# A transformer block on one core: the next step's Q, K and V projections of batch 0 placed behind the query-major scores, modulation chunks moved, the batch loop written out

## The chip, the core and the metric

The kernel runs on one NeuronCore of a Trainium2 chip. The core has five engines that run their own instruction streams and wait for each other by semaphores: TensorE (PE in the profile, its weight loads PEld), VectorE (DVE), ScalarE (ACT), GpSimd (POOL) and SyncE (SP), which here issues all DMAs. The metric is the device time of one execution in microseconds (us); lower is better.

## The reference

The block is computed in float32 for a batch of B = 4 sequences of S = 1024 tokens and C = 512 channels, with 16 heads of 32 channels and an MLP of 2048 channels:

```python
mod = silu(c) @ ada_w.T + ada_b
shift_msa, scale_msa, gate_msa, shift_mlp, scale_mlp, gate_mlp = split(mod, 6)
h = layernorm(x) * (1 + scale_msa) + shift_msa
q, k, v = split_heads(h @ qkv_w.T + qkv_b)
attn = softmax(where(mask, q @ k.T * HD ** -0.5, -1e9)) @ v
x = x + gate_msa * (attn @ proj_w.T + proj_b)
h = layernorm(x) * (1 + scale_mlp) + shift_mlp
x = x + gate_mlp * (gelu(h @ fc1_w.T + fc1_b) @ fc2_w.T + fc2_b)
```

## The kernel before

**Tiling.** The 16 heads are taken in G = 4 groups of HG = 4 heads (128 channels), so there are 16 attention steps n = 4b + g. The MLP of a batch is cut into four parts by hidden channels; part m runs inside attention step n = m + 4. Steps 0 to 3 (batch 0) therefore have no MLP beside them (`m is None`), steps 4 to 15 have one, and the last batch's MLP runs alone at the end. `loops` (L340) calls `step` on each engine: step 0, a hardware loop `Fori` over steps 1 and 2, step 3, then a `Fori` over batches 1 and 2 whose body `batch` (L352) holds four steps, the middle two again in a `Fori`, then batch 3.

**One step.** (a) Q, K and V of the group are projected from `h1`: 16 pieces of one 128x128 weight against 512 columns, each piece two matmul records, four pieces to a half of Q or K (`query_or_key`, L1162) or V (`v_piece`, L1122). VectorE adds the bias and masks padded tokens (`mask_q_or_k`, L932) into `qf`, `kf`; ScalarE makes the rounded halves `q_hi`, `k_hi` (L714, L719), GpSimd the rests `q_lo`, `k_lo` (L577, L581). SyncE copies them with 24 DMAs of 128 KB (`stack_q`, `stack_k`, L391 and L401) into `q_st` and `k_st`, in which a head has its 97 rows beneath each other. V is transposed by TensorE (L1204) and copied to `v_tok`. (b) 32 query units: for each head and each 128 queries, TensorE makes a 128x1024 score (L1319), VectorE its negative maximum (L1008), ScalarE the exponentials for the denominators (L747). The scores go round three PSUM tiles `pair[0..2]`. After some scores TensorE does a filler into the fourth PSUM tile, `tail` (`fillers` L68, `fill` L1286). In steps 0 to 3 these are the eight V pieces of the next step (in `tail`'s second half) and, from step 1, the eight projections of the previous step's attention (L1159, first half), which VectorE adds to `attn_acc` (L924); in later steps eight V pieces and 24 pieces of fc2. (c) 32 key units: scores again, transposed and with the maximum as two further rows (L1333), ScalarE's exponentials `probs` (L756), and the sum with V (`weigh`, L1271, into `tail`). Near the end the first half of Q of the next step is projected (L1166), after the last `weigh` the other half and K; with them the next step begins.

**What sets the order.** Each engine's stream is written out by hand. `probs` lies in the same SBUF region as `qf`, `kf` and their four parts, and `q_st`, `k_st` are read to the end of (c), so (a) of a step comes wholly behind (c) of the one before, but for the half of Q in PSUM. SyncE's queue of batch 0: loads, stacks of Q and K, `w_qkv` of the next step, rows of maxima (L469), denominators (L472), `w_proj`.

**Around batch 0.** The modulation `mod` comes from six weight chunks `ada_w` of 1 MB (`modulate_chunk`, L1066): chunks 0 and 1 before the first norm; 2 to 5 in step 0 between the V transposes and the first score (2 and 5, the gates, as eight wide matmul records each, L1072; 3 and 4 as 64 records of four columns, L1077). Step 3 also normalises batch 1 (`statistics`, `normalize1`, L815 and L820; transposes L1090; results to `h1` on ScalarE and VectorE). In the first step of batches 1 to 3 ScalarE writes eight mask rows into the stacks, one behind each GELU (`mask_row_of_head`, L672).

## Time and profile before

| | us |
|---|---|
| median of 3 runs (lowest, highest) | 2329.59 (2322.93, 2329.64) |
| the profiled execution | 2326.19 |
| its span, first to last instruction | 2324.4 |
| TensorE busy | 2158.1 (93% of the span) |
| ScalarE busy | 1419.8 (61%) |
| VectorE busy | 1177.0 (51%) |
| GpSimd busy | 569.1 (24%) |

The mean granted TensorE clock of the execution is 0.961 of full speed. A record of a matmul shows a modelled end, so a busy TensorE is not one at its peak; at the lower clock the records are longer and the busy share rises. An "issue" in brackets behind a row is idle time in which the engine waited for nothing that the profile shows.

### The profile page before, as it was taken

What the parts mean: (1) busy time and instruction counts of PE and PEld (TensorE: products, weight loads), DVE (VectorE), ACT (ScalarE), POOL (GpSimd) and SP (SyncE); (2) the same over time, 40 slices, a digit from 0 to 9 for tenths busy, and PEclk for the clock granted to TensorE, in tenths of its full rate; (3) what the DMA queues carried; (4) which work ended last, traced back from release to release, by engine and by line L of the source; (5) the groups of instructions that cost most, each with busy time, mean ns of one, the idle gap of its engine ahead of it and who ended that gap; (6) DMA issues with size and microseconds to landing.
All of it is one profiled execution on the core that took longest, in us unless ns stands there. A gap on an engine that the chain in (4) does not pass through costs nothing.

```text
span 2324.4 us, 25988 instructions
## 1 busy us (share of the span) xinstructions
PE 2158.1 (93%) x8800; PEld 1270.9 (55%) x8800; DVE 1177.0 (51%) x1673; ACT 1419.8 (61%) x1997; POOL 569.1 (24%) x427
## 2 busy tenths in 40 slices
PE   7897888899999999989999999999999999998998
PEld 5443334347465565636556474655647465564777
DVE  3617174747254364826627263665726254374224
ACT  3567586867648384857738466676846658376111
POOL 0200100034130312145221121344312130334442
PEclk9888989999999999989999999999999999999999
DMA  8302202032130203135130301416021030403110
GB/s 268 102 11 60 51 28 70 6 98 93 56 91 20 68 24 88 64 95 158 50 86 25 83 26 33 120 43 199 24 71 39 25 85 19 109 24 114 37 54 36
DMA packets 56546, 160.02 MB, mean 69 GB/s; under 512 B 8432, under 2 KB 10992, under 8 KB 51584
## 3 DMA queue, kind: packets, MB, share of 16 engines
q1 hardware_dynamic: 56448, 158.75, 23.8%
q8 instruction: 56, 0.92, 0.2%
q14 instruction: 42, 0.34, 0.0%
HBM read 92.64 MB, written 14.70 MB: 46 GB/s over the span
## 4 chain that ended last, share of the span: by engine, by line
PE 69%; issue 11%; DVE 9%; ACT 8%; POOL 3%; DMA 1%; SPq 0%; ACTq 0%; DVEq 0%; POOLq 0%
PE tail L1136 12%; PE tail L1103 11%; PE tail L1280 10%; PE pair L1333 10%; PE pair L1166 8%; PE pair L1319 7%; DVE neg_max L1008 6%; PE pair L1103 4%; ACT probs L756 3%; ACT pair L747 3%; PE pair L1159 3%; PE tail L1129 2%; DVE attn_acc L924 1%; PE tail L1077 1%; POOL h_lo L546 1%
## 5 line engine op out<-in xcount | busy, mean ns | idle before, releaser
L1008 DVE TENSOR_REDUCE neg_max<-pair 128x1 f32<-128x1024 f32 x512 | 609.8, 1219 | 76.1 <-PE pair L1319 64.9
L747 ACT ACTIVATE pair<-pair,neg_max 128x1024 f32<-128x1024 f32 x512 | 557.4, 1089 | 121.6 <-DVE neg_max L1008 112.2
L756 ACT ACTIVATE probs<-pair 128x1024 f32<-128x1024 f32 x512 | 493.6, 1022 | 89.5 <-PE pair L1333 45.6
L1319 PE MATMUL pair<-k_st,q_st 97*128 97x512 f32 x1024 | 388.4, 464 | 73.4 <-ACT pair L747 47.4
L1333 PE MATMUL pair<-q_st,k_st 99*128 99x512 f32 x1024 | 338.1, 452 | 20.1 <-ACT probs L756 14.3
L1333 PEld LDWEIGHTS pair<-q_st,k_st 99*128 99x128 f32 x1024 | 182.4, 202 | 248.4 <-ACT probs L756 166.9
L1319 PEld LDWEIGHTS pair<-k_st,q_st 97*128 97x128 f32 x1024 | 190.2, 196 | 222.5 <-ACT pair L747 133.4
L1280 PE MATMUL tail<-probs,v_tok 128*32 128x512 f32 x2048 | 278.7, 623 | 0.6 <-ACT probs L756 0.6
L531 POOL TENSOR_TENSOR w_lo<-w_raw,w_hi 128x512 fp32r<-128x512 f32 x112 | 140.0, 1282 | 480.3 <-DVE fc_bias L906 418.5
L1166 PE MATMUL pair<-h,w_qkv 128*128 128x512 f32 x512 | 230.1, 602 | 8.1 <-issue 8.1
L539 POOL TENSOR_TENSOR u_lo<-u_full,u_hi 128x512 fp32r<-128x512 f32 x128 | 167.7, 1315 | 222.0 <-DVE u_hi L912 222.0
L912 DVE CAST u_hi<-u_full 128x512 fp32r<-128x512 f32 x128 | 77.6, 613 | 273.7 <-ACT u_full L665 225.5
L1038 DVE TENSOR_TENSOR attn_ch<-tail,den_bc 128x512 f32<-128x512 f32 x32 | 22.1, 692 | 361.3 <-PE tail L1280 361.0
L665 ACT ACTIVATE u_full<-tail,fc_bias 128x512 f32<-128x512 f32 x96 | 66.1, 688 | 197.5 <-PE tail L1103 196.2
L1166 PEld LDWEIGHTS pair<-h,w_qkv 128*128 128x128 f32 x512 | 95.4, 191 | 142.4 <-issue 132.4
L577 POOL TENSOR_TENSOR q_lo<-qf,q_hi 128x1024 fp32r<-128x1024 f32 x16 | 37.6, 2351 | 492.3 <-ACT q_hi L714 492.3
L1129 PE MATMUL tail<-h,w_qkv 128*128 128x512 f32 x256 | 134.8, 612 | 2.6 <-ACT h L619 1.7
L1103 PE MATMUL tail<-h_hi,w_lo 128*128 128x512 f32 x384 | 110.8, 410 | 7.6 <-ACT h_hi L656 7.6
L929 DVE TENSOR_TENSOR mlp_acc<-tail,mlp_acc 128x512 f32<-128x512 f32 x128 | 87.6, 685 | 52.0 <-PE tail L1136 51.6
L714 ACT ACTIVATE q_hi<-qf 128x1024 fp32r<-128x1024 f32 x16 | 16.9, 1057 | 158.1 <-DVE qf L937 158.1
L1103 PE MATMUL tail<-h_lo,w_hi 128*128 128x512 f32 x384 | 106.9, 400 | 2.0 <-POOL h_lo L546 2.0
L1103 PE MATMUL tail<-h_hi,w_hi 128*128 128x512 f32 x384 | 107.1, 401 | 0.0
(125 smaller groups left out, 2564.8 us busy)
## 6 DMA issues: line engine op xcount, KB each, us to landing
w_raw<-in_wfc SPq DMA_DIRECT2D x16, 1026.0 KB, 5.2
q_st<-q_hi SPq DMA_DIRECT2D x128, 128.0 KB, 2.4
k_st<-k_hi SPq DMA_DIRECT2D x128, 128.0 KB, 2.4
w_raw<-in_wfc SPq DMA_DIRECT2D x16, 1024.0 KB, 4.8
w_qkv<-in_wqkv SPq DMA_DIRECT2D x17, 769.5 KB, 4.3
x_next<-in_x SPq DMA_DIRECT2D x4, 2048.0 KB, 8.6
attn_acc<-in_x SPq DMA_DIRECT2D x4, 2048.0 KB, 9.8
mlp_acc<-in_fc_b SPq DMA_DIRECT2D x4, 2048.0 KB, 16.9
```

What stands on the lines that cost most here:

```text
L531: done = nc.gpsimd.tensor_tensor(lo[:, cols], w_raw[:, cols], hi[:, cols].bitcast(F32), ALU.subtract)
L539: nc.gpsimd.tensor_tensor(u_lo[:, j, cols], u_full[:, i % 4, :], u_hi[:, j, cols].bitcast(F32), ALU.subtract).then_inc(u_ready, 1)
L747: nc.scalar.activation(dst[:, :], dst[:, :], ACT.Exp, bias=neg_max[:, t:t + 1], accum_out=den[:, t:t + 1]).then_inc(exp_done, 1)
L756: nc.scalar.activation(probs[:, (kt % 2) * HG + h, :], place(units, "key", j)[:, :], ACT.Exp).then_inc(exp_done, 1)
L1008: nc.vector.tensor_reduce(neg_max[:, t:t + 1], place(units, "score", t)[:, :], AX_X, ALU.max, negate=True).then_inc(neg_max_ready, 1)
L1103: last = nc.tensor.matmul(dst, w[:, (k * JT + j) * P:(k * JT + j + 1) * P], h[:, k, half * N:(half + 1) * N], start=a == 0 and k == 0, sto ...
L1129: last = nc.tensor.matmul(tail[:, place * N:(place + 1) * N], w_qkv[:, (2 * KT + k) * P:(2 * KT + k + 1) * P], h1[:, k, half * N:(half + 1 ...
L1136: last = nc.tensor.matmul(tail[:, half * N:(half + 1) * N], u[:, j, tt * P:(tt + 1) * P], w[:, j * C:(j + 1) * C], start=term == 0 and j = ...
L1166: last = nc.tensor.matmul(pair[place][:, half * N:(half + 1) * N], w_qkv[:, (i * KT + k) * P:(i * KT + k + 1) * P], h1[:, k, half * N:(hal ...
L1280: last = nc.tensor.matmul(tail[h * HD:(h + 1) * HD, half * N:(half + 1) * N], v_tok[:, kt, h * HD:(h + 1) * HD], probs[:, (kt % 2) * HG + ...
L1319: last = nc.tensor.matmul(dst[:, half * N:(half + 1) * N], q_st[0:MAX_ROW, h, qt * P:(qt + 1) * P], k_st[0:MAX_ROW, h, half * N:(half + 1) ...
L1333: last = nc.tensor.matmul(dst[:, half * N:(half + 1) * N], k_st[0:MAX_ROW + 2, h, kt * P:(kt + 1) * P], q_st[0:MAX_ROW + 2, h, half * N:(h ...
```

## The change

Steps 0 to 3 are rewritten; all loops over steps of batch 0 and over batches 1 and 2 are written out (the inner loop of a batch stays a `Fori`).

- In steps 0, 1 and 2 the fillers behind the query units are Q, K and V of the next step (24 pieces, one behind each of the first scores) and, in steps 1 and 2, the eight projections between them, so that every score has one. All go through both halves of `tail`; before the first piece into a half TensorE waits until its last content was read (`free_half`). The half of Q in the key units and the projections between two steps are gone there.
- A second set of stacks, `alt_q` and `alt_k` (in the region of `ada_w` and `h2`), takes the odd steps of batch 0, primed by two DMAs. SyncE issues the stacks of step n + 1 in step n, ahead of the rows of maxima of step n. ScalarE waits for all of them before its first exponential of the key units.
- `q_hi` and `k_hi` of steps 1 to 3 are made by GpSimd, the copy to `v_tok` by ScalarE. V of step 0 comes after its Q and K and uses both halves of `tail`.
- Modulation: chunks 2 and 5 stay before the first score (both into `tail`), chunks 3 and 4 become fillers of step 3 behind every fourth score; their weights are loaded into `mlp_acc`. Loads of batch 0 stand behind the first stacks in SyncE's queue; `w_qkv` of step n + 2 is loaded in step n.
- The statistics of batch 1 are made in step 0, its normalisation in step 1.
- In batches 1 to 3 both mask rows of a head are written behind the first four GELUs, and the variance of the next batch's norm comes before K is masked.

```diff
+def fillers(n, with_mlp):
...
+    elif n == G - 1:
+        slots = [(4 * (c * KT + f), ("ada", 3 + c, f)) for c in range(2) for f in range(KT)]
+        slots += [(t, ("v", half, k)) for half in range(HALVES) for k, t in enumerate(((5, 6, 7, 9), (17, 18, 19, 21))[half])]
+        slots += [(t, ("proj", tt, 0)) for tt, t in enumerate((1, 3, 11, 13, 15, 23, 25, 27))]
     else:
-        slots = [(V_FIRST + 3 * index, piece) for index, piece in enumerate(values)]
-        if with_proj:
-            slots += [(2 * tt + 1 if tt < TT // 2 else 6 * tt - 15, ("proj", tt, 0)) for tt in range(TT)]
+        groups = [(what, half) for what in ("q", "k", "v") for half in range(HALVES)]
+        pieces = []
+        for index, (what, half) in enumerate(groups):
+            pieces += [(what, half, k) for k in range(KT)]
+            if n:
+                pieces.insert(len(pieces) - 2, ("proj", index, 0))
+        if n:
+            pieces += [("proj", tt, 0) for tt in range(len(groups), TT)]
+        slots = list(enumerate(pieces))
...
+def tail_half(n, what, i):
+    if n is None:
+        return i % 2
+    if n == G - 1:
+        return 0 if what == "ada" else 1
+    return (i + 1) % 2 if what == "proj" and i < 6 else i % 2
...
+        def ada(i):
+            return ada_late[:, i - 3] if i in (3, 4) else ada_w[:, {0: 0, 1: 1, 2: 2, 5: 3}[i]]
+        def stacks(n):
+            return (alt_q, alt_k) if isinstance(n, int) and n < G and n % 2 else (q_st, k_st)
...
-            step(0, 0, None, 0)
-            with eng.Fori(1, G - 1) as g:
+            for g in range(G - 1):
...
-            with eng.Fori(1, B - 1) as b:
+            for b in range(1, B - 1):
...
+            def load_wqkv(n):
+                sp.wait_ge(v_ch_ready, HALVES * n)
+                sp.dma_start(w_qkv[:, :], at(wqkv, n % G)).then_inc(wqkv_loaded, 16)
...
+            def lone_step(n, ln1):
+                if n == 0:
+                    stack_q(0)
+                    stack_k(0)
+                    load_wqkv(1)
+                    sp.dma_start(attn_acc[:, :, :], row_block(x, 0)).then_inc(acc_loaded, 16)
+                    sp.wait_ge(norm_t[0], TT)
+                    sp.dma_start(x_next[:, :, :], row_block(x, 1)).then_inc(x_loaded, 16)
+                    for i in (3, 4):
+                        sp.dma_start(ada(i), ada_wt[i]).then_inc(ada_loaded[i], 16)
+                    sp.dma_start(w_proj[:, :], at(wproj, 0)).then_inc(wproj_loaded, 16)
+                    sp.dma_start(w_raw[:, :], at(wfc1, 0)).then_inc(raw_loaded, 16)
+                    sp.wait_ge(ada_done, 4)
+                    sp.wait_ge(mask_rows, 2)
+                    sp.dma_start(alt_k[STACK:STACK + 3, :, :].bitcast(F32), k_st[STACK:STACK + 3, :, :].bitcast(F32)).then_inc(alt_primed, 16)
+                    sp.dma_start(alt_q[MASK_ROW:MASK_ROW + 1, :, :].bitcast(F32), q_st[MASK_ROW:MASK_ROW + 1, :, :].bitcast(F32)).then_inc(alt_primed, 16)
+                    sp.wait_ge(gates_ready, 3)
+                    sp.dma_start(gate_dram, gate_rows[:, :]).then_inc(gates_stored, 16)
+                    sp.dma_start(bias_dram, gate_bias[:, 0:C]).then_inc(gates_stored, 16)
+                    sp.wait_ge(gates_stored, 32)
+                    load_rows(0)
+                if n < G - 1:
+                    stack_q(n + 1)
+                    stack_k(n + 1)
+                else:
+                    sp.wait_ge(k_full_ready, HALVES * (n + 1))
+                    sp.dma_start(mask_u8[:, :], mask[ln1:ln1 + 1].broadcast_to((P, S))).then_inc(mask_loaded, 16)
+                late_rows_and_denominators(n)
+                if n < G - 1:
+                    load_wqkv(n + 2)
+                if n > 0:
+                    load_wproj(n, n)
+                if n == G - 1:
+                    sp.wait_ge(ada_done, 6)
+                    sp.dma_start(mlp_acc[:, :, :], fc2_b.broadcast_to((P, TT, C))).then_inc(mlp_acc_loaded, 16)
             def step(n, g, m, b, ln1=None, ln2=None, fin=None):
+                if m is None:
...
+                if m is not None or known(n, 0):
+                    q_low(n)
+                    if ln2 is not None:
+                        h2_low(ln2, 0)
+                    k_low(n)
+                if m is None and n < G - 1:
+                    pool.wait_ge(q_full_ready, HALVES * (n + 2))
+                    nc.gpsimd.tensor_copy(q_hi[:, :], qf[:, :]).then_inc(q_hi_ready, 1)
+                    q_low(n + 1)
+                    pool.wait_ge(k_full_ready, HALVES * (n + 2))
+                    nc.gpsimd.tensor_copy(k_hi[:, :], kf[:, :]).then_inc(k_hi_ready, 1)
+                    k_low(n + 1)
...
+                k_done = nc.scalar.activation(k_st[MASK_ROW:MASK_ROW + 1, h, :], row, ACT.Copy, scale=NEG, bias=-NEG)
+                q_done = nc.scalar.activation(q_st[MASK_ROW:MASK_ROW + 1, h, :], row, ACT.Copy)
                 if h == HG - 1:
-                    done.then_inc(mask_rows, 1)
+                    k_done.then_inc(mask_rows, 1)
+                    q_done.then_inc(mask_rows, 1)
             def fc2_high(m, alone=False):
...
+            def lone_start(n, ln1):
+                if n == 0:
+                    q_high(0)
+                    k_high(0)
+                    for half in range(HALVES):
+                        v_out(0, half, half)
+                    return
+                if n == 1:
+                    standard_deviation(0, 1)
+                act.wait_ge(v_t, n + 1)
+                nc.scalar.activation(v_tok[:, :, :].rearrange("p t c -> p (t c)"), pair[V_PAIR][:, :], ACT.Copy).then_inc(v_ready, 1)
+                if ln1 is not None:
+                    for t in range(0, TT, 2):
+                        evacuate(0, ln1, t)
...
-                            v_out(n + 1, half, v_half(half, m is not None))
+                            elif known(n, 0) and half == 0:
+                                act.wait_ge(gates_stored, 32)
+                            v_out(n + 1, half, tail_half(None if m is not None else n, what, half))
...
+                if m is None and n < G - 1:
+                    for h in range(HG):
+                        act.wait_ge(stack_loaded[h], 16 * 6 * (n + 2))
...
                     gate_row(0)
                     gated_bias_row()
-                    dve.wait_ge(ada_done, 6)
+                    dve.wait_ge(ada_done, 4)
                     gate_row(1)
-                    modulation(1)
-                if ln1 is not None:
+                    scale_q_weights(1)
+                elif m is None and ln1 is not None:
+                    pick_mod(0, ln1)
...
+                    if ln1 is not None:
+                        variance1(ln1)
+                        pick_mod(0, ln1)
+                    mask_q_or_k(n, 1)
...
+                    if ln1 is not None:
+                        normalize1(ln1)
...
+                        elif what in ("q", "k"):
+                            mask_half(n + 1, 0 if what == "q" else 1, i, tail_place(tail_half(n, what, i)))
+                        elif what == "ada" and i == 4:
+                            dve.wait_ge(ada_done, 6)
+                            modulation(1)
...
                 turned_out(2)
-                scale_q_weights(n + 1)
+                if m is not None:
+                    scale_q_weights(n + 1)
                 dve.wait_ge(den_spread, n + 1)
                 nc.vector.tensor_copy(den_bc[:, :], place(units, "spread", 0)[:, :]).then_inc(den_bc_ready, 1)
                 if m is not None:
                     fc1_high(m + 1)
-                elif known(g, G - 1):
+                elif n < G - 1:
+                    scale_q_weights(n + 2)
+                else:
                     fc1_high(0)
+                if known(n, 0):
+                    variance1(1)
+                if known(n, 1):
+                    normalize1(1)
...
                 if known(n, 0):
                     pe.wait_ge(wq_scaled, 2)
                     query_or_key(Q_PAIR, 0)
-                query_or_key(Q_PAIR, 1)
+                if m is not None or known(n, 0):
...
+                if known(n, 0):
+                    for half in range(HALVES):
+                        for k in range(KT):
+                            v_piece(0, half, k, half)
...
+                    for half, i in enumerate((2, 5)):
+                        for k in range(KT):
+                            modulate_row(i, k, half)
                 if m is not None and not known(g, 0):
...
@@ -1224,14 +1370,6 @@
                     pe.wait_ge(w_ready, 2 * m + 1)
                     pe.wait_ge(attn_ready, HALVES * n)
                     fc1(m, 0, h2_lo_at=TT * ln2 + TT // 2 if ln2 is not None else None)
-                if known(n, 0):
-                    pe.wait_ge(mod_step, 2)
-                    pe.wait_ge(v_ch_ready, HALVES)
-                    pe.wait_ge(k_full_ready, HALVES)
-                    for i in range(2, 6):
-                        modulate_chunk(i)
-                    pe.wait_ge(mod_step, 4)
...
+                    if n % 2:
+                        pe.wait_ge(alt_primed, 32)
+                    if n < G - 1:
+                        pe.wait_ge(wq_scaled, 2 * n + 4)
                 units = query_units() + key_units()
...
+                def free_half(what, i):
+                    earlier, j = held_earlier(n, what, i) or (None, None)
+                    if earlier is None and n > 0:
+                        pe.wait_ge(attn_ready, HALVES * n)
+                    elif earlier is None:
+                        pe.wait_ge(gates_ready, 3)
+                    if earlier == "proj":
+                        pe.wait_ge(proj_added, TT * (n - 1) + j + 1)
+                    elif earlier in ("q", "k"):
+                        pe.wait_ge((q_full_ready, k_full_ready)[earlier == "k"], HALVES * (n + 1) + j + 1)
+                    elif earlier == "v":
+                        pe.wait_ge(v_ch_ready, HALVES * (n + 1) + j + 1)
                 def fill(t):
...
-                if more:
+                if more and (m is not None or n == G - 1):
                     pe.wait_ge(wq_scaled, 2 * n + 4)
                     pe.wait_ge(exp_done, 2 * TILES * n + TILES + Q_EARLY_AFTER)
                     query_or_key(Q_PAIR, 0)
```

## Rows read from the trace of the kernel before

**Rows 1.** Windows, batch 0: stretch, length, busy (records) of PE, PEld, DVE, ACT, POOL, clock, DMA, GB/s.
```profile
77.70:120.20 42.50, 33.53 (x82) 16.45 (x83) 35.91 (x34) 36.83 (x63) 11.12 (x9) 0.82 0.17 63
120.20:165.00 44.80, 43.40 (x205) 16.88 (x203) 5.60 (x13) 33.15 (x36) 0.00 (x0) 0.87 0.01 2
165.00:182.20 17.20, 11.46 (x37) 5.43 (x33) 4.88 (x7) 2.11 (x2) 4.69 (x2) 0.94 0.55 122
182.20:227.40 45.20, 37.06 (x97) 18.76 (x97) 41.28 (x43) 35.48 (x62) 0.00 (x0) 0.91 0.17 42
227.40:270.60 43.20, 41.66 (x205) 16.50 (x205) 4.87 (x12) 33.38 (x37) 1.28 (x1) 0.92 0.03 8
...
376.50:400.40 23.90, 16.99 (x69) 10.37 (x65) 19.80 (x49) 10.65 (x21) 4.69 (x2) 0.93 0.64 138
400.40:443.40 43.00, 35.30 (x98) 17.13 (x98) 40.97 (x43) 35.49 (x63) 0.00 (x0) 0.96 0.05 19
443.40:488.50 45.10, 43.14 (x204) 16.84 (x204) 6.25 (x17) 33.50 (x37) 6.29 (x5) 0.89 0.09 31
```

**Rows 2.** The chain that ended last, end of step 0 to step 1: start, length, what.
```profile
159.59 3.63 PE pair L1166 x8
...
170.67 2.35 POOL q_lo L577
...
177.54 2.34 POOL k_lo L581
...
179.90 2.24 DMA k_st<-k_lo
```

**Rows 3.** Windows of step 5, query units and key units, columns as in Rows 1.
```profile
673.90:720.50 46.60, 45.19 (x179) 33.06 (x178) 42.23 (x43) 40.54 (x66) 7.55 (x6) 1.00 0.09 29
720.50:762.20 41.70, 39.45 (x206) 14.96 (x204) 6.42 (x18) 32.19 (x36) 5.02 (x4) 1.00 0.08 27
```

**Rows 4.** The same chain, from the modulation chunks to the first score.
```profile
62.42 9.17 PE tail L1077 x64
71.59 4.87 PE pair L1072 x8
...
77.72 0.74 PE pair L1319 x2
```

**Rows 5.** Timeline of SyncE's queue, step 1: two stack DMAs issued.
```profile
178.19 1.22 SPq L388 DMA_DIRECT2D k_st<-k_hi  x2
```

**Rows 6.** Windows during the first loads and at the end of step 0's query units.
```profile
36.00:44.00 8.00, 7.13 (x17) 2.98 (x17) 0.13 (x2) 0.69 (x1) 0.00 (x0) 1.00 1.01 396
...
120.00:122.00 2.00, 1.21 (x3) 0.38 (x2) 1.97 (x3) 1.22 (x4) 0.00 (x0) 0.50 0.00 0
```

**Rows 7.** The chain in step 4: a V piece, a score, a piece of fc2.
```profile
550.89 0.86 PE tail L1129 x2
551.75 0.47 PE pair L1319 x2
...
554.98 0.93 PE tail L1136 x4
```

**Rows 8.** Timeline of VectorE, step 1: start, length, line, operation, [idle before, releaser].
```profile
175.61 0.75 DVE L937 SCALAR_TENSOR_TENSOR kf<-pair,w_qkv,mask_u 128x512 f32<-128x512 f32 x1 [2.68 <-PE pair L1166]
...
192.59 2.35 DVE L1008 TENSOR_REDUCE neg_max<-pair 128x1 f32<-128x1024 f32 x2
194.85 0.68 DVE L924 TENSOR_TENSOR attn_acc<-tail,attn_acc 128x512 f32<-128x512 f32 x1
195.45 2.35 DVE L1008 TENSOR_REDUCE neg_max<-pair 128x1 f32<-128x1024 f32 x2
```

**Rows 9.** Timeline of TensorE: starts of steps 3, 4, 4's scores and 8.
```profile
392.11 3.82 PE L1090 MATMUL pair<-ident,x_next 128*128 128x128 f32 x20 [4.17 <-DVE x_next L832]
...
488.52 3.70 PE L1166 MATMUL pair<-h,w_qkv 128*128 128x512 f32 x8
...
541.35 0.79 PE L1319 MATMUL pair<-k_st,q_st 97*128 97x512 f32 x2 [1.93 <-ACT q_st L681]
...
1036.78 5.37 PE L1166 MATMUL pair<-h,w_qkv 128*128 128x512 f32 x8 [8.08 <-issue]
```

More of the change, by code:

```diff
@@ L50 @@
 FC2_HIGH_AT = 2
-V_FIRST = 8
 EARLY = HG - 1
@@ L81, in fillers, with held_earlier @@
     return at, {t: [u for u in due if due[u] == t] for t in due.values()}
-def v_half(half, with_mlp):
-    return half if with_mlp else 1
+def tail_half(n, what, i):
[4 more added lines that the diff above has]
+    return (i + 1) % 2 if what == "proj" and i < 6 else i % 2
+def held_earlier(n, what, i):
+    order = []
+    for units in (fillers(n, False)[0][t] for t in sorted(fillers(n, False)[0])):
+        order += [(w, j) for w, j, part in units if part == 0]
+    same = [u for u in order[:order.index((what, i))] if tail_half(n, *u) == tail_half(n, what, i)]
+    return same[-1] if same else None
 def query_units():
@@ L1132, in v_piece, with query_or_key_piece @@
                     last.then_inc(v_full, 1)
+            def query_or_key_piece(i, half, k, dst):
+                last = nc.tensor.matmul(dst, w_qkv[:, (i * KT + k) * P:(i * KT + k + 1) * P],
+                                        h1[:, k, half * N:(half + 1) * N], start=k == 0, stop=k == KT - 1)
+                if k == KT - 1:
+                    last.then_inc(qkv_full, 1)
             def fc2_term(tt, term, u, w, half):
@@ new lines, in fill @@
+                def fill(t):
+                    for what, i, part in at.get(t, ()):
+                        half = tail_half(None if m is not None else n, what, i)
+                        if m is None and part == 0:
+                            free_half(what, i)
+                        if what == "fc2":
+                            if i < 2 and part == 0 and more:
+                                pe.wait_ge(v_ch_ready, HALVES * (n + 1) + i + 1)
+                            fc2_piece(m, i, part)
+                        elif what == "proj":
+                            if i == 0:
+                                pe.wait_ge(wproj_gated, n)
+                            project(n - 1, (i,), beside_scores=True)
+                        elif what in ("q", "k"):
+                            query_or_key_piece(0 if what == "q" else 1, i, part, tail_place(half))
+                        elif what == "ada":
+                            modulate_column(i, part)
@@ L1297, in fill @@
                         elif more:
[L1298 to L1300 removed]
+                            if m is not None and part == 0:
+                                pe.wait_ge(gelu_ready, JT * HALVES * (m + 1) - 1 + i)
+                            v_piece(n + 1, i, part, half)
                 for p, (what, i) in enumerate(units):
```

315 lines of the change are left out of this document (145 added, 170 removed).

## The prediction, made before the change was run

> **What bounds the kernel now.** I read the windows by stage first, because the change lies almost wholly in batch 0. Each step there has three stretches: a boundary, query units, key units; step 1 takes 17.2 + 45.2 + 43.2 us, and step 2 repeats it [rows 1]. The chain of waits says what ends each. In the boundary it is not TensorE: its second half of Q and its K are over early, then the chain runs through GpSimd's `q_lo` and `k_lo` (2.35 and 2.34 us) and the landing of a stack DMA (2.24 us) [rows 2]; TensorE is busy 11.46 of the 17.2 us, and all others stand still for most of it. In the query units VectorE is nearest to its limit (41.28 of 45.2 us), TensorE has some room (37.06, partly at the lower clock). In the key units TensorE is the bound (41.66 of 43.2) and VectorE nearly free (4.87) [rows 1]. So the boundary is dead time, and the question is whether the query units can swallow its work. Step 5 is the model to look at: there every score has a filler behind it, and the query units take 46.6 us, the key units 41.7 us, both at full clock (2.4 GHz) [rows 3]. Last I looked for long idle times of TensorE elsewhere: one stands at the start of step 8.
>
> **The change part by part**, against the profiled execution (2326.2 us, 1.8 more than its span and 3.4 below the median of the runs shown).
>
> *Start of step 0.* The 64 records of chunks 3 and 4 leave the path to the first score: 9.17 us. The gate chunk behind them ran at the lower clock (4.87 us for eight records) [rows 4]; what it does at another place in time I do not count. V moves behind Q and K at no cost, since the same pieces are done. New on this path is `w_qkv` of step 1, whose scaled Q weights TensorE now awaits before the first score: its load stands behind the stacks of K and can only start when V is out. With 0.61 us per issue [rows 5] SyncE ends the stacks some 7 us after `k_lo`, at about 61 us; 0.77 MB at 396 GB/s [rows 6] are 2 us and a landing is about 2.2 us [rows 2], so it is there at about 65 us, three before the new first score at 77.7 - 9.2 = 68.5. I take **-9.2**, bounds -11.5 (other waits between chunks go too) and -6 (the load is late).
>
> *Boundaries 0-1 and 1-2.* Left are the transposes of V, about 1 us, and the first score; the second score waits for the copy of V, beside the first one's maximum. 17.2 becomes 1.2: **-16.0 each, -32.0**. ScalarE's switch to the square root at the start of step 1 hides behind the last `weigh` and these transposes.
>
> *Query units of steps 1 and 2.* By [rows 7] a piece of Q, K or V takes TensorE 0.86 us and a score 0.47, so 1.33 per score. VectorE does two maxima and an addition in 2.86 us, 1.175 a maximum and 0.51 for the addition as the rows overlap; a masked half (0.75) costs 0.58 likewise [rows 8]. A group of five scores with one half of Q or K and one projection is 5 x 1.175 + 0.51 + 0.58 = 6.97 us on VectorE against 6.65 on TensorE: 1.39 per score for 20 scores. With V the bound is TensorE, 1.33 for ten; the last two scores are 1.69 each (maximum and addition). Sum 27.9 + 13.3 + 3.4 = 44.6. Step 5 is 2.4 over its own sum of 8 x 1.33 + 24 x 1.40 = 44.2 [rows 3, 7] (the turn of the maxima, start and end); I add the same: 47.0, against 45.2 now: **+1.8 each, +3.6**. Bounds -1 and +6 each: PE and VectorE are both within 5% of full, so a wait for a half of `tail` can no longer hide.
>
> *Query units of step 0.* 24 scores at 1.33 and eight at 1.14 to 1.175, plus 2.4: 43.7 against 42.5: **+1.2** (0 to +5).
>
> *Query units of step 3.* The 64 four-column records come here, eight behind each fourth score. I count half of their 9.17 us as hidden, since in today's stretch TensorE is busy 35.30 of 43.0 us [rows 1, 4]; V and projections now share a half of `tail`, which adds waits for ScalarE's copy: **+4.5** (0 to +9).
>
> *Key units.* In steps 0, 1 and 2 the half of Q leaves them: 3.63 us [rows 2]. Besides, these stretches now begin at the lower clock (0.87 to 0.92 on average), step 5's at full clock: 41.7 with its half of Q [rows 1, 3]. With fuller query units before them I expect about half of the difference back in step 0 and more in 1 and 2: 44.8 to 39.6 (**-5.2**), 43.2 to 38.6 (**-4.6 each, -9.2**), step 3 45.1 to 43.4 (**-1.7**, keeps its half of Q). Bounds for each: nothing but the Q half, and step 5's length. Here one page differs from the rows. The clock stood at 1.2 GHz in 120 to 122 us while TensorE had work in 1.21 of 2 us [rows 6]. The Trainium skill, "TensorE: Matmul & The Clock Gate", Part 1, calls half rate the idle state, left under sustained work; read so, all key stretches would run like step 5's, and the sum would be about 4 us lower. Since the row shows the low level in a stretch with work, I stay between.
>
> *Boundary 2-3.* From the first transpose of normalised x to the first score are 8.3 us [rows 1, 9], set by the evacuations into `h1`, and they stay; before them remain V's transposes and ScalarE's copy, 2 us. The statistics (VectorE, in step 0) and the scaling (in step 1) lie in key units where VectorE works 5 of 43 us. 23.9 becomes 10.2: **-13.7** (-12 to -15).
>
> *Mask rows.* The first score of step 4 waits 1.93 us for the last mask row [rows 9], as in two more steps; the rows now end after the fourth GELU. **-5.8** (0 if ScalarE, with two rows per GELU, delays fc1).
>
> *The batch loop.* At the start of step 8 TensorE waits 8.08 us for nothing that the profile shows, and its eight records then take 5.37 us at the lower clock against 3.70 at step 4 [rows 9]. It is the one place where a `Fori` over whole batches jumps back; written out, there is no jump: **-9.7** (0 to -10).
>
> *Off the path as long as their cover holds:* the stacks of the next step. K of step 1 + 1 is complete after 20 scores, 27.9 us; masking 0.75, GpSimd's copy (bounded by 0.5 and 1 of `k_lo`'s 2.34), `k_lo` 2.34, 12 issues 7.3, landing 2.24: 42.9 of the 47.0 us that the query units last, and ScalarE's first key exponential is 1.5 later. Rows of maxima stand behind them in SyncE's queue and are made at about 40 us: covered too. In step 0 the queue has 8.1 MB of loads ahead of the gates and these stacks: 20 us at 396 GB/s [rows 6], from 61 us on, then 24 issues (15 us) and a landing: about 100 us, or as late as K allows, of 112. At half that rate it would be late by 7. GpSimd's `start_sums` and `gate_projection` slide behind four more operations, in a stretch where it is busy 11.12 of 42.5 us [rows 1].
>
> Sum: -9.2 - 32.0 + 3.6 + 1.2 + 4.5 - 5.2 - 9.2 - 1.7 - 13.7 - 5.8 - 9.7 = **-77.2 us**, 2326.2 to **2249 us**.
>
> **The rivals.**
> 1. *The query units become the bound.* VectorE and TensorE interlock over `tail` and a score costs 1.6 us instead of 1.39: +6.7 in steps 1 and 2, +4 in 0, +3 in 3: 2269 us. For it: both engines near full. Against: step 5, where TensorE is busy 45.19 and VectorE 42.23 of 46.6 us together [rows 3].
> 2. *Late stacks.* ScalarE's wait for the next stacks replaces the boundary's, 7 us in each of three steps: 2270 us. For it: one serial queue. Against: the margin of 4 to 5 us worked out above.
> 3. *The loop edit does nothing,* because step 8's wait is another: 2259 us. Against: step 4, entered without a jump back, starts with no such wait [rows 9].
> 4. *Slower: TensorE falls to 1.2 GHz in the filled query units.* A filled score then costs 2.66 instead of 1.39; for 88 of them 112 us: 2361 us. It decides once more than 77 / 112, two thirds, of these scores run so. For it: the low level beside work [rows 6]. Against: step 5, with as much work behind each score, has 1.00 throughout [rows 3].
>
> **How the numbers follow.** A run of this kernel can tell about 0.3% (7 us) from no change. Forecast 0.66, rivals 1 and 2 0.12 and 0.09, rival 3 0.08, rival 4 0.03, and 0.02 that two or three of the first three together eat most of the gain. Forecast's own spread is about 12 us either way from the bounds; rivals 1 to 3 lie within 2259 to 2275. Range 2234 to 2275. Faster 0.95, same 0.02, slower 0.03.
>
> **What would show it.** In the changed profile: the first score of step 0 near 68 us; gaps of about 1.2 us before the scores of steps 1 and 2 with no DMA as releaser; query units of 47 us with VectorE over 95% busy; ScalarE's first key exponential released by TensorE, not by a stack DMA; the clock at 1.00 in steps 1 and 2; step 3's first score 10 us after the last `weigh`; no wait of TensorE at the start of step 8 and none for a mask row before the scores of steps 4, 8 and 12. The prediction is wrong if the query units of steps 1 and 2 pass 53 us, or a key stretch starts with a wait for stacks.

## The result, and the profile after

| | us | executions |
|---|---|---|
| kernel before, median (lowest to highest) | 2326.93 (2322.93 to 2329.64) | 4 |
| changed kernel | 2245.61 (2237.88 to 2253.89) | 4 |
| ratio, with its 95% interval | 0.9655 (0.9616 to 0.9693) | |
| profiled execution, before | 2326.19 (span 2324.4, mean clock 0.961) | 1 |
| profiled execution, changed kernel | 2240.41 (span 2238.5, mean clock 0.977) | 1 |

The forecast was 2249 us, range 2234 to 2275; the change is clearly faster, by 81 us in the medians and 85.8 us between the two profiled executions. The sum held, but two of its terms did not, in opposite directions; the rest of this document is mostly about them.

Windows of the changed kernel, columns as in [rows 1]: query and key units of step 0, the boundary, query and key units of step 1, then the boundary 2-3, query and key units of step 3.

```profile
68.90:116.40 47.50, 40.34 (x114) 21.65 (x114) 44.13 (x39) 36.42 (x63) 17.87 (x13) 0.87 0.74 224
116.40:157.80 41.40, 40.25 (x197) 15.90 (x197) 10.42 (x28) 34.66 (x38) 0.00 (x0) 0.86 0.06 21
157.80:158.60 0.80, 0.80 (x12) 0.80 (x9) 0.70 (x2) 0.00 (x0) 0.00 (x0) 1.00 0.00 0
158.60:204.70 46.10, 43.86 (x133) 23.45 (x131) 43.52 (x46) 38.84 (x65) 6.79 (x4) 1.00 0.32 70
204.70:243.40 38.70, 36.18 (x199) 13.81 (x197) 8.98 (x23) 32.28 (x36) 1.29 (x1) 1.00 0.09 29
...
329.00:337.70 8.70, 5.18 (x45) 4.29 (x41) 5.96 (x19) 6.72 (x17) 0.00 (x0) 1.00 0.00 0
337.70:383.80 46.10, 40.28 (x162) 25.39 (x162) 42.45 (x48) 36.28 (x63) 0.00 (x0) 0.96 0.01 2
383.80:429.20 45.40, 44.57 (x205) 17.20 (x205) 5.93 (x15) 33.01 (x36) 6.29 (x5) 0.85 0.24 77
```

Against [rows 1], the boundary 0-1 has gone from 17.2 to 0.8 us, and the query units of step 1, which now hold all of Q, K, V and the projections, are only 0.9 us longer (46.1 against 45.2), with VectorE busy 43.52 and TensorE 43.86 of them. The clock is 1.00 through step 1 (before: 0.91 and 0.92). Step 0 is the exception: its query units have become 5 us longer, 47.5 against 42.5.

TensorE's timeline in the changed kernel (start, length, line, operation, in brackets the idle time before and its releaser): the V transposes and first score of step 1, the first score of step 4, the start of step 8 and the first score of step 12.

```profile
157.77 1.09 PE L1346 MATMUL pair<-ident,v_ch 128*128 128x128 f32 x8
158.62 0.71 PE L1483 MATMUL pair<-alt_k,alt_q 97*128 97x512 f32 x2
...
477.23 0.63 PE L1483 MATMUL pair<-k_st,q_st 97*128 97x512 f32 x2
...
961.56 1.92 PE L1421 MATMUL tail<-probs,v_tok 128*32 128x512 f32 x16
963.41 3.70 PE L1271 MATMUL pair<-h,w_qkv 128*128 128x512 f32 x8
...
1546.56 0.62 PE L1483 MATMUL pair<-k_st,q_st 97*128 97x512 f32 x2
```

None has a wait in brackets. In [rows 9] step 4's first score waited 1.93 us for a mask row, and step 8 began with 8.08 us of nothing and 5.37 us for the eight records that take 3.70 here.

The stacks, in step 1 of the changed kernel: SyncE issues the last one at 196.75 us, then the first rows of maxima at 199.43; TensorE's first key score begins at 204.69, and ScalarE's first key exponential at 206.26 without a wait, behind the last of the query exponentials.

```profile
196.75 0.59 SPq L418 DMA_DIRECT2D k_st<-k_lo  x1
199.43 0.69 SPq L468 DMA_DIRECT2D alt_q<-max_rows  x1
...
204.69 1.49 PE L1497 MATMUL pair<-alt_q,alt_k 99*128 99x512 f32 x4
...
206.26 1.01 ACT L866 ACTIVATE probs<-pair 128x1024 f32<-128x1024 f32 x1
```

With a landing of 2.24 us [rows 2] that is a margin of 206.3 - 199.6 = 6.7 us for ScalarE. The tighter one is TensorE's: the rows of maxima stand behind the stacks in SyncE's queue. They are issued 2.1 us after the last stack's issue has ended; with 2.72 us for this DMA (v_first below) they land at 202.15, 2.5 us before the first key score begins. By this sum, stacks more than 4.6 us later would make TensorE wait.

### The profile page after: what moved, and what is told of

It is laid out like the page before. It is cut to its first block, busy times and chain, and to the rows that moved or that the text cites. A ratio compares the mean times of both kernels' runs of the same rounds, so it can differ in the third digit from the quotient of the medians.

```text
span 2238.5 us, 24630 instructions
## 1 busy us (share of the span) xinstructions
PE 2112.1 (94%) x8800; PEld 1255.8 (56%) x8800; DVE 1175.9 (53%) x1670; ACT 1415.2 (63%) x1994; POOL 576.6 (26%) x433
## 4 chain that ended last, share of the span: by engine, by line
PE 75%; DVE 11%; ACT 9%; issue 4%; POOL 1%; DMA 0%; SPq 0%; ACTq 0%; DVEq 0%
PE tail L1278 12%; PE tail L1241 12%; PE tail L1421 11%; PE pair L1497 11%; PE pair L1271 7%; PE pair L1483 7%; DVE neg_max L1135 7%; PE pair L1241 4%; ACT probs L866 3%; PE pair L1301 3%; ACT pair L852 3%; PE tail L1264 2%; DVE attn_acc L1035 1%; POOL h_lo L612 1%; ACT x_next L730 1%
## 5 line engine op out<-in xcount | busy, mean ns | idle before, releaser
L1483 PE MATMUL pair<-k_st,q_st 97*128 97x512 f32 x896 | 334.8, 456 | 27.5 <-ACT pair L852 21.5
L1497 PE MATMUL pair<-q_st,k_st 99*128 99x512 f32 x896 | 287.6, 441 | 16.7 <-ACT probs L866 16.1
L1497 PEld LDWEIGHTS pair<-q_st,k_st 99*128 99x128 f32 x896 | 154.1, 196 | 210.2 <-ACT probs L866 148.2
L1483 PEld LDWEIGHTS pair<-k_st,q_st 97*128 97x128 f32 x896 | 165.8, 192 | 145.3 <-ACT pair L852 81.2
L1271 PE MATMUL pair<-h,w_qkv 128*128 128x512 f32 x416 | 187.3, 603 | 2.4 <-DVE w_qkv L998 2.4
L1271 PEld LDWEIGHTS pair<-h,w_qkv 128*128 128x128 f32 x416 | 77.6, 191 | 111.2 <-issue 103.6
L1264 PE MATMUL tail<-h,w_qkv 128*128 128x512 f32 x256 | 129.7, 591 | 0.0
L1278 PE MATMUL tail<-w_hi,u_lo 128*128 128x512 f32 x384 | 105.6, 397 | 0.0
```

The lines of the kernel that those rows point to most:

```text
L1264: last = nc.tensor.matmul(tail_place(place), w_qkv[:, (2 * KT + k) * P:(2 * KT + k + 1) * P], h1[:, k, half * N:(half + 1) * N], start=k = ...
L1271: last = nc.tensor.matmul(dst, w_qkv[:, (i * KT + k) * P:(i * KT + k + 1) * P], h1[:, k, half * N:(half + 1) * N], start=k == 0, stop=k == ...
L1278: last = nc.tensor.matmul(tail[:, half * N:(half + 1) * N], u[:, j, tt * P:(tt + 1) * P], w[:, j * C:(j + 1) * C], start=term == 0 and j = ...
L1483: last = nc.tensor.matmul(dst[:, half * N:(half + 1) * N], stacks(n)[0][0:MAX_ROW, h, qt * P:(qt + 1) * P], stacks(n)[1][0:MAX_ROW, h, hal ...
L1497: last = nc.tensor.matmul(dst[:, half * N:(half + 1) * N], stacks(n)[1][0:MAX_ROW + 2, h, kt * P:(kt + 1) * P], stacks(n)[0][0:MAX_ROW + 2 ...
```

## The experiments

Times are medians. Besides the time I give the microseconds at 1.2 GHz, worked out as 2 x (1 - mean clock) x time for each execution and averaged. Over the fourteen executions of the changed kernel the two go together: a straight line through them is time = 2211.6 + 0.271 x (microseconds at 1.2 GHz), with a scatter of 1.3 us about the line (2.8 at most), from 2232.7 us at a mean clock of 0.982 to 2253.9 at 0.966. The last column takes each kernel's time to the same clock with this slope. For kernels other than the changed one that is an estimate: those of before lie too close together in clock (0.959 to 0.963 on one chip) to have a slope of their own.

| kernel | executions | median us | us at 1.2 GHz | us less 0.271 x those |
|---|---|---|---|---|
| before | 31 | 2327.6 | 184 | 2278.1 |
| loop_only | 6 | 2315.9 | 172 | 2269.5 |
| loop_mask | 6 | 2299.7 | 140 | 2262.5 |
| changed kernel (three groups) | 14 | 2243.4 | 114 | 2211.6 |
| mask_back | 5 | 2250.9 | 131 | 2217.3 |
| sums_late (two groups) | 10 | 2230.9 | 83 | 2208.3 |
| sums_chained | 4 | 2230.5 | 91 | 2208.3 |
| v_spread | 5 | 2238.1 | 98 | 2210.5 |
| spread_both | 5 | 2239.4 | 92 | 2212.8 |
| v_first | 6 | 2260.9 | 145 | 2223.9 |

### Why step 0 became longer: sums_late, after_again, after_third, sums_chained

The chain of waits of the changed kernel shows where step 0's extra time is (start, length, what).

```profile
100.26 1.24 DVE neg_max L1135
101.50 0.02 issue
101.52 4.61 DVE max_cols L1109
106.13 0.02 issue
106.15 0.18 DVE max_cols L1111
106.33 1.15 DVE neg_max L1135
...
107.50 2.35 ACT pair L852 x4
109.85 0.04 issue
109.89 1.24 PE pair L1483 x2
```

A cast of 128x24 numbers, the first turn of the maxima, takes 4.61 us; its subtraction, as large, takes 0.18. GpSimd's timeline in the same kernel has its gate work there, and TensorE's (last line) a wait of 5.26 us behind the cast:

```profile
94.99 9.88 POOL L630 TENSOR_TENSOR attn_acc<-attn_acc,row 128x512 f32<-128x512 f32 x8
104.82 1.27 POOL L637 TENSOR_TENSOR w_proj<-w_proj,gate 128x512 f32<-128x512 f32 x1
...
108.76 0.48 PE L1489 MATMUL pair<-ident,max_cols 128*128 128x128 f32 x1 [5.26 <-ACT pair L852]
```

The cast ends at 106.12, where GpSimd's work ends (106.09). In the kernel before the same work ran from 85.6 to 96.7 us, ahead of that turn, and the cast took 0.18 us:

```profile
85.63 9.88 POOL L554 TENSOR_TENSOR attn_acc<-attn_acc,row 128x512 f32<-128x512 f32 x8 [23.54 <-DMA row<-bias_dram]
95.46 1.28 POOL L561 TENSOR_TENSOR w_proj<-w_proj,gate 128x512 f32<-128x512 f32 x1
...
109.53 0.18 DVE L987 CAST max_cols<-neg_max 128x24 fp32r<-128x24 f32 x1
```

The rival is the DMA traffic of the stretch, 224 GB/s against 63 [rows 1].

```diff
                 if known(g, 0):
+                    if known(n, 0):
+                        pool.wait_ge(stat_t_ready, 3)
                     start_sums(b)
```

> The changed kernel, but in step 0 GpSimd starts the eight additions of the projection's bias row and the scaling of w_proj (11.1 us together) only after VectorE has copied out the denominators' rows (third turn of step 0, about 124 us). Theory A: VectorE's 4.60 us for the first turn's cast (0.18 us in other steps) is time in which GpSimd's instructions hold it off. Then the cast takes about 0.18 us here, TensorE's 5.26 us wait behind it goes, the query units of step 0 shrink from 47.5 to about 43 us, and the time is at least 4.4 us below the changed kernel's; up to about 12 us if the 23.9 us at 1.2 GHz that follow the wait go with it. Theory B: the cast is slow because of the DMA traffic of that stretch (224 GB/s): the cast stays at 4.6 us and the time does not move. Theory C: GpSimd's work now holds up other VectorE work in the key units: query units 43 us, key units of step 0 longer than 41.4 us by as much.

Timeline of VectorE in sums_late, the same cast and subtraction:

```profile
98.82 0.18 DVE L1111 CAST max_cols<-neg_max 128x24 fp32r<-128x24 f32 x1
99.03 0.18 DVE L1113 TENSOR_TENSOR max_cols<-neg_max,max_cols 128x24 f32<-128x24 f32 x1
```

Windows of sums_late, query and key units of step 0:

```profile
66.20:109.30 43.10, 40.14 (x113) 21.59 (x113) 39.66 (x39) 36.17 (x63) 6.80 (x4) 0.92 0.80 247
109.30:151.30 42.00, 40.81 (x196) 15.89 (x196) 10.40 (x28) 34.71 (x38) 11.15 (x9) 0.84 0.06 21
```

Theory A holds: the cast is back at 0.18 us, with more DMA traffic beside it (247 GB/s), so B falls; the query units are 43.1 us. GpSimd's 11.15 us in the key units lengthen them little (42.0 against 41.4), so C is at most a small part. The median is 2231.35 us against 2242.73 for the changed kernel on the same chip (ratios to before 0.9591, 0.9572 to 0.9610, and 0.9627, 0.9606 to 0.9648). Of these 11 us, 3.3 stand at equal clock; the others go with fewer microseconds at 1.2 GHz (83 against 114 on average). Those of step 0 itself stayed, 20.5 us against 23.9 in the first profile, so why later steps had fewer is not shown. The kernel was executed ten times in two groups, and is faster than either kernel of this case.

> The changed kernel once more, beside the others on the same chip: 2238 to 2254 us. If the time differs between its executions by the granted clock alone, a run at a mean clock of 0.979 takes about 2238 us and one at 0.966 about 2254 us; if the spread has another source, clock and time do not go together.

> The changed kernel once more, beside the other two: 2233 to 2254 us. Its first-turn cast on VectorE in step 0 stands beside GpSimd's additions as in the two profiles so far (4.60 us in one, 0.92 us with 1.21 us of the subtraction behind it in the other): a third sample of how long VectorE is held off.

The time did go with the clock, as the line above says. Of the cast there are now four samples beside the same work of GpSimd: 4.60 us in the first profile, 4.59 in after_third, 4.60 in mask_back (below), but in after_again, where it started equally long after GpSimd's first addition (6.5 us), VectorE's timeline has this:

```profile
98.58 0.92 DVE L1109 CAST max_cols<-neg_max 128x24 fp32r<-128x24 f32 x1
99.54 1.21 DVE L1111 TENSOR_TENSOR max_cols<-neg_max,max_cols 128x24 f32<-128x24 f32 x1
100.67 1.21 DVE L1135 TENSOR_REDUCE neg_max<-pair 128x1 f32<-128x1024 f32 x1
```

There VectorE got in after each single addition. The maxima, read from PSUM, were not held up (1.21 us). The query units of step 0 took 44.9 us in this execution, in the first profile 47.5:

```profile
65.90:110.80 44.90, 40.36 (x113) 21.71 (x113) 41.47 (x39) 36.39 (x63) 17.86 (x13) 0.90 0.78 236
```

The last run puts a gap behind each addition:

```diff
                     done = nc.gpsimd.tensor_tensor(attn_acc[:, t, :], attn_acc[:, t, :], row2[:, :], ALU.add)
+                    if known(b, 0) and t < TT - 1:
+                        done.then_inc(sum_step, 1)
+                        pool.wait_ge(sum_step, t + 1)
```

> The changed kernel, but each of GpSimd's eight additions in step 0 waits until the one before it has ended. Theory A: VectorE can get in only where GpSimd's stream has a gap, and back to back it can lose several times: with the gaps the cast takes at most one addition, 1.3 us, in every execution. Theory B: which of the two goes first is decided anew at each instruction whatever the gap: the cast is again anywhere from 0.2 to 4.6 us.

Timeline of VectorE in sums_chained:

```profile
99.28 0.18 DVE L1113 CAST max_cols<-neg_max 128x24 fp32r<-128x24 f32 x1
99.50 0.18 DVE L1115 TENSOR_TENSOR max_cols<-neg_max,max_cols 128x24 f32<-128x24 f32 x1
```

GpSimd was at its additions from 92.75 to 103.50 us, and neither operation was held up. But the cast happened to start near the end of one of them:

```profile
98.16 1.27 POOL L631 TENSOR_TENSOR attn_acc<-attn_acc,row 128x512 f32<-128x512 f32 x1
```

It ended at 99.43, so the cast had 0.15 us of it left to wait for, and the subtraction came in the gap behind it. This profile agrees with A but is hardly a test of it, and B is not excluded. The additions take 10.75 us in place of 9.88, on an engine with room. The time speaks for the gaps: the four executions lie at 2207.2 to 2209.5 us at equal clock, those of sums_late at 2207.1 to 2209.3 and those of the changed kernel at 2208.8 to 2213.0.

### The batch loop: loop_only

```diff
-            with eng.Fori(1, B - 1) as b:
+            for b in range(1, B - 1):
                 batch(b, b + 1)
```

> The kernel before, with nothing changed but that the loop over batches 1 and 2 is written out. Theory of the prediction: TensorE's 8.08 us at the start of step 8 are the jump back, and the eight records behind it at 1.2 GHz (5.37 us against 3.70) follow from it: 8 to 10 us less than the kernel before, no wait at the start of step 8. Rival: the wait belongs to something else at that place (the first instructions of a batch, a queue): it is still there, and the time is that of the kernel before within 2 us.

TensorE's timeline at the start of step 8, where [rows 9] has the 8.08 us:

```profile
1028.67 1.92 PE L1280 MATMUL tail<-probs,v_tok 128*32 128x512 f32 x16
1030.52 3.70 PE L1166 MATMUL pair<-h,w_qkv 128*128 128x512 f32 x8
```

The wait is gone and the records are at full clock; 2315.91 us against 2326.61 on the same chip (ratio 0.9957, 0.9941 to 0.9973), 10.7 us, at equal clock 8.6. It was the jump back. The inner loop of a batch, still a hardware loop in all these kernels, shows no such wait. The Trainium skill, "Runtime: NRT & Kernel Launch", section "Instruction fetch mechanics", says that a taken branch out of the pages at hand stalls the engine until its target is fetched; the traces agree that this jump costs time, 8.08 us. That the time is a fetch, and why the inner loop's jump shows none, is not shown by any run here.

### The mask rows: loop_mask and mask_back

In loop_mask both rows of a head stand behind each of the first four GELUs, added to loop_only; mask_back puts one row behind each of eight GELUs again in the changed kernel:

```diff
-                    if mask_b is not None and i < HG:
-                        mask_rows_of_head(mask_b, i)
+                    if mask_b is not None:
+                        mask_row_of_head(mask_b, i)
```

> The kernel before with the loop over batches written out and both mask rows of a head written behind the first four GELUs (batch 0 as before). Theory of the prediction: 1.93 us less at the first score of steps 4, 8 and 12, 5.8 us less than with the loop alone, some 15 us less than the kernel before. Rival: two rows behind each GELU slow ScalarE, the fifth GELU comes later, and the gain is 0 to 2 us. What is then left of the 81 us between the kernel before and the changed one (some 66 us) is batch 0.

> The changed kernel with the mask rows of batches 1 to 3 as before (one behind each of eight GELUs). The prediction's theory: the first scores of steps 4, 8 and 12 wait some 2 us each for the last row, 5.8 us in all, and nothing else changes. Rival theory, from the loop-and-mask run (16 us by the medians, 11 us between two profiled executions): the clock falls behind each of these waits, and every one costs 1 to 1.5 us more in the step that follows; then 10 to 16 us slower than the changed kernel on the same chip, with more microseconds at 1.2 GHz.

The first run, 16.2 us less than loop_only in the medians, excludes its own rival (0 to 2 us) and raised the one of the second expectation. The second run shows how to read that. TensorE at the first scores of step 4 in mask_back:

```profile
475.61 0.70 PE L1485 MATMUL pair<-k_st,q_st 97*128 97x512 f32 x2 [2.10 <-issue]
476.15 1.02 PE L1266 MATMUL tail<-h,w_qkv 128*128 128x512 f32 x2
...
477.77 1.91 PE L1266 MATMUL tail<-h,w_qkv 128*128 128x512 f32 x2
```

The wait is back (2.10 us), and behind it a piece takes 1.91 us instead of 1.02: the clock has fallen. The first 10 us from the first score of steps 8 and 12 in mask_back show the same, with waits of 2.01 us before them:

```profile
1012.80:1022.80 10.00, 9.49 (x24) 5.20 (x24) 6.37 (x6) 7.54 (x11) 2.59 (x3) 0.83 0.00 1
1551.90:1561.90 10.00, 9.64 (x25) 5.15 (x25) 6.50 (x6) 7.69 (x11) 2.74 (x3) 0.83 0.00 0
```

Step 4 has 0.83 as well, and in after_third, without the waits, all three have 1.00. The kernel takes 2250.92 us against 2244.17 for the changed one on the same chip, 6.8 us; at equal clock 5.7 us, the 5.8 of the prediction; loop_mask against loop_only is 7.0 at equal clock. So the waits are worth 6 to 7 us, and the other 9 of loop_mask go with 32 fewer microseconds at 1.2 GHz. The low stretch right behind each of the three waits is part of them.

### The cover of the stacks: v_first

On top of sums_late, with V ahead of Q and K among the fillers of steps 1 and 2:

```diff
-        groups = [(what, half) for what in ("q", "k", "v") for half in range(HALVES)]
+        groups = [(what, half) for what in (("v", "q", "k") if n else ("q", "k", "v")) for half in range(HALVES)]
```

> As the base, but in steps 1 and 2 the fillers come in the order V, Q, K, so K of the next step is complete 10 scores later, 14.4 us. The prediction held the stacks off the path by a margin of 4 to 5 us; the changed kernel shows 6.7 us in step 1 (last landing about 199.5, ScalarE's first key exponential at 206.3). If that margin is right, each of the two steps becomes 8 to 10 us longer (the early rows of maxima stand behind the stacks in SyncE's queue), 15 to 20 us in all, and a few more from the clock. If something else sets the beginning of the key units, the time stays within 3 us.

The chain of waits at the end of step 1's query units in v_first:

```profile
197.35 0.67 DVE kf L1050
...
199.19 2.35 POOL k_lo L623
...
207.19 0.59 SPq L418
207.82 2.72 DMA alt_q<-max_rows
```

TensorE's timeline in v_first, the first key score behind it:

```profile
210.68 2.04 PE L1499 MATMUL pair<-alt_q,alt_k 99*128 99x512 f32 x4 [11.47 <-DMA alt_q<-max_rows]
```

This is the prediction's rival 2 made on purpose, but for the engine that waits: not ScalarE for the stacks. TensorE waits 11.47 us, in both steps, for the rows of maxima, which stand behind twelve stacks in SyncE's queue. From first score to first score steps 1 and 2 take 98.6 and 104.2 us, in sums_late 85.6 and 93.4: 23.8 us more, and 30 in the median, the clock being lower as well (145 us at 1.2 GHz against 83). At equal clock it is 15.6 us, within the 15 to 20 expected; what I put at "a few more from the clock" was as much again. The order of the fillers alone decides between the gain and the loss of a third of it.

### Two attempts on the clock: sums_late2, v_spread, spread_both

> The kernel with GpSimd's gate work of step 0 moved behind the third turn, once more, as the base of the next three on the same chip: 2228 to 2237 us, and a stretch of some 20 us at 1.2 GHz behind the eight scores of step 0 that have no filler (100 to 120 us).

It was 2230.44 us, with the clock of the query units' end at the lower level as expected. v_spread moves the V pieces of step 0, and spread_both also some projections of step 3:

```diff
+        if not n:
+            slots = [(t if t < 16 else 2 * t - 16, piece) for t, piece in slots]
...
-        slots += [(t, ("proj", tt, 0)) for tt, t in enumerate((1, 3, 11, 13, 15, 23, 25, 27))]
+        slots += [(t, ("proj", tt, 0)) for tt, t in enumerate((3, 11, 13, 15, 23, 26, 29, 31))]
```

> As the base, but in step 0 the eight V pieces stand behind scores 16, 18, ... 30 instead of 16 to 23, so that no eight scores at the end are bare. Theory A: the clock falls behind the bare scores because TensorE has work in only some 0.47 of each 1.18 us there; with the pieces spread the stretch of 20 us at 1.2 GHz gets shorter or goes, and the time falls by up to 20 x 0.27 = 5 us (a microsecond at 1.2 GHz has cost 0.27 us over nine executions of the changed kernel). Theory B: the beginning of the key units (waits of 0.2 to 0.9 us on ScalarE) lets it fall: the stretch and the time stay.

> As v_spread, and in step 3 the projections are moved so that the last scores have fillers (behind 26, 29 and 31; the bare ones are 1, 2, 10, 14, 22, 25, 27 and 30). Theory A: the 13.7 us at 1.2 GHz at the end of step 3's query units go as well, another 2 to 4 us. Theory B: they stay, no change against v_spread. If the early bare scores of step 3 now let the clock fall instead, it is slower by as much.

Windows of v_spread, query and key units of step 0:

```profile
66.50:108.00 41.50, 38.29 (x113) 20.42 (x113) 39.17 (x39) 35.39 (x62) 6.79 (x4) 1.00 0.85 257
108.00:149.70 41.70, 38.64 (x197) 14.68 (x198) 10.38 (x28) 35.10 (x40) 11.19 (x9) 0.92 0.07 21
```

In step 0 theory A holds for the stretch: the clock stays at 1.00 through the query units (0.92 in sums_late), and the two stretches take 83.2 us, in sums_late 85.1. The time that theory A gave, up to 5 us less, did not come: the kernels are 8 and 9 us slower than sums_late2 on the same chip. Part of it goes with more microseconds at 1.2 GHz in later steps, in which nothing was changed: steps 5 and 6 of the profiled v_spread take 132.9 and 136.7 us from first score to first score, in sums_late2 129.8 and 135.0. In spread_both even the time at equal clock is 4 us higher. Its profile shows the third case of its expectation: from 332 to 342 us, behind the early bare scores of step 3, the clock is at 1.2 GHz, and the query units of step 3 take 50.3 us, in v_spread 46.1. But in after_again, without that edit, they took 50.0, so one profile does not tie it to the edit. Why the two are slower is not settled, and they are failed attempts.

## Why the prediction was right, and where it was not

Each stretch of batch 0 between the two profiled executions, in us; the length before stands in [rows 1, 4], that of step 2 is read in the same way.

| step of the prediction | forecast | measured |
|---|---|---|
| start of step 0 (first score 77.7 to 68.9) | -9.2 | -8.9 |
| query units, step 0 | +1.2 | **+5.1** |
| key units, step 0 | -5.2 | -3.5 |
| boundaries 0-1 and 1-2 | -16.0 each | -16.3 each |
| query units, steps 1 and 2 | +1.8 each | +0.8, +1.9 |
| key units, steps 1 and 2 | -4.6 each | -4.5, -5.9 |
| boundary 2-3 | -13.7 | -15.2 |
| query and key units, step 3 | +4.5, -1.7 | +3.1, +0.2 |
| batch 0, all these | -61.7 | -59.4 |
| batch loop and mask rows, with all else behind batch 0 | -15.5 | **-26.5** |
| all | -77.2 | -85.9 |

One pair of profiles carries some microseconds of its own. In loop_only and loop_mask, with batch 0 as before, step 0's first score stands at 82.4 and 81.7 us; in the three profiles of the changed kernel it stands at 65.9 to 68.9. That -8.9 meets -9.2 so closely belongs to this pair.

**What held.** The mechanism, stretch by stretch: the boundary was dead time and the query units could swallow its work, in 46.1 us where 47.0 was worked out from VectorE's 1.175 us per maximum. Rivals 1 and 4 did not come: 46.1 us, clock 1.00; loop_only rules out rival 3. The stacks kept off the path with 6.7 us to spare for ScalarE where I had some 5, and 4.6 for TensorE, whose rows of maxima behind them I had called covered without a margin; v_first shows that it was TensorE's that ran out. The loop's term (9.7) was 10.7 when done alone and 8.6 at equal clock, and the mask rows' 5.8 was 5.7 at equal clock.

**The step that failed** is the line on GpSimd: that its bias sums and the gating of `w_proj` could slide behind four more operations at no cost, in a stretch where GpSimd had room. I had asked whether GpSimd had time and whether anyone waited for the result, not what runs on VectorE at the new place. There it met the first turn of the maxima, on the path through ScalarE to TensorE (5.26 us of waiting). The term was +5.1 instead of +1.2; with the gate work moved the stretch is 43.1 us, where 43.7 was forecast. That is one execution: two more profiles show the same hold-up, and after_again a smaller one (44.9 us). sums_late prices it at 3.3 us at equal clock, and the times differ by 11 us.

**The term that was too small** is the clock. I had put some 7 us of clock into the sum (1.6 + 1.0 + 1.0 + 1.7 in the key units, 1.7 at the loop). Over the 31 and 14 executions the microseconds at 1.2 GHz fell from 184 to 114; at 0.271 each that is 19 us (an estimate, with the changed kernel's slope for both), and what remains, 2278.1 - 2211.6 = 66.5 us, stands against 70 in the forecast without clock. So the sum came out by a missed cost of about 4 us and an undercounted gain of about 12, partly by luck. In steps 1 and 2 it shows where: every score has a filler, and the stretches of step 1 at 0.91 and 0.92 are at 1.00. Behind batch 0 the forecast had -15.5 and got -26.5, and the granted clock there rose from 0.97 to 0.98 on average. That gain belongs to the two small edits. loop_mask, which has only these, takes 1808.3 us behind batch 0, the kernel before 1835.9 and the changed one 1809.3:

```profile
493.90:2302.20 1808.30, 1727.46 (x7256) 1064.43 (x7252) 939.11 (x1331) 1105.38 (x1553) 529.09 (x392) 0.99 0.24 69
```

In the medians it is 27.9 us faster than before. At equal clock the two edits are worth 2278.1 - 2262.5 = 15.6 us, close to the forecast's 15.5; some 12 more go with 44 fewer microseconds at 1.2 GHz (184 to 140), and of these the forecast had counted 1.7. How these stretches fall in a single execution stays open: v_spread shows that they move in steps that were not touched. Batch 0 alone is worth 2262.5 - 2211.6 = 50.9 us at equal clock, where the forecast without its clock terms had 56.4.

## What to carry to other kernels

Before moving work to another place on an engine with room, look at what the engine beside it does there: here 11 us of harmless GpSimd work cost VectorE 4.4 us in an operation of 0.18 (in three of four profiles), at the one point where TensorE depended on it. When dead time at a boundary is to be filled from the stretch before, the order of the fillers matters as much as their number: what feeds a long chain (split, copy, landing) goes first, and what is needed late goes last. And a wait taken from TensorE is worth more than its length where the clock falls behind it, so time and clock are read together before a small term is called wrong.

## What the runs showed of the hardware

- VectorE's cast of 128x24 numbers in SBUF (0.18 us alone) took 4.60, 4.59 and 4.60 us beside a stream of GpSimd additions and the scaling of `w_proj` behind them, ending each time within 0.05 us of that stream's end, and 0.92 us in a fourth profile, where it got in after one addition; with a wait between the additions it took 0.18, in one profile where it met a gap. The Trainium skill, "SBUF — State Buffer", section "Who interferes with whom", says that VectorE and GpSimd share a pair of ports: an operation of VectorE with two inputs in SBUF, or one in a two-port mode, which a cast can enter, contends with a GpSimd instruction that reads SBUF, the one that is first holds the pair for its whole instruction, and a reduction is not touched. The traces agree on who is held up (cast and subtraction, not the maxima, 1.21 us). But the wait was not one instruction of 1.25 us: in three of four profiles VectorE waited out the addition at hand, two more and the scaling of `w_proj`.
- A microsecond at 1.2 GHz cost this kernel 0.27 us, by the line through its fourteen executions, and the 21 us between the fastest and the slowest of them (2232.7 to 2253.9) go with the clock with a scatter of 1.3 us (2.8 at most).
- The jump back of the batch loop cost TensorE 8.08 us once, that of the inner loop nothing that the profile shows.
